# Entry and epilogue of a routed feed-forward stage: order of loads, weight split by expert, interleaved statistics

**Profiler page.** The page is one execution under the profiler, slowest core; times in us unless marked ns, Lnnn a source line. Parts: engine busy times, 40 slices in busy tenths (PEclk is TensorE's granted clock), DMA queues, the critical chain, the costliest instruction groups (busy, mean ns, idle before and its releaser), DMA issues.

```text
span 5193.6 us, 106403 instructions
## 1 busy us (share of the span) xinstructions
PE 3853.4 (74%) x27129; PEld 3044.9 (59%) x27129; DVE 4090.6 (79%) x19356; ACT 1595.8 (31%) x3181; POOL 3547.2 (68%) x3629
## 2 busy tenths in 40 slices
PE   5667777777777777775777777777777777769998
PEld 4445555555555555554555555555555555559997
DVE  5667777777777777775888888888888888868888
ACT  2323333333232323232222222222222222224443
POOL 0077777777777777775777777777777777735554
PEclk8778888888888888887777777777777777779999
DMA  4444444444444444443555555555555555533333
GB/s 128 118 118 125 122 124 121 124 121 124 122 124 122 124 121 122 123 122 93 139 142 142 143 139 144 139 143 141 141 143 141 143 142 143 139 80 88 88 93 83
DMA packets 424028, 648.49 MB, mean 125 GB/s; under 512 B 134116, under 2 KB 314236, under 8 KB 423667
## 3 DMA queue, kind: packets, MB, share of 16 engines
q0 software_dynamic: 162816, 458.71, 34.1%
q1 hardware_dynamic: 260887, 186.89, 13.0%
HBM read 562.02 MB, written 84.24 MB: 124 GB/s over the span
## 4 chain that ended last, share of the span: by engine, by line
POOL 45%; issue 25%; DVE 19%; PE 5%; DMA 4%; ACT 1%; SPq 1%; DVEq 1%; POOLq 0%; ACTq 0%
POOL G L584 45%; PE p_acc L764 3%; DMA G<-table,src_w 2%; DVE rs L354 2%; DVE rs L352 1%; DMA xg<-in_x 1%; DVE G L1378 1%; DVE stats L1578 1%; DVE rs L351 1%; DVE xg L1576 1%; ACT hs L959 1%; DVE x L1246 1%; DVE xg L1583 1%; DVE rs L1160 1%; DVE xg L1585 1%
## 5 line engine op out<-in xcount | busy, mean ns | idle before, releaser
L584 POOL DMA_INDIRECT G<-table,src_w x3392 | 3226.7, 951 | 1319.3 <-issue 1265.2
L764 PE MATMUL p_acc<-G,onehot 128*128 128x265 f32 x6784 | 2196.8, 486 | 120.2 <-DVE G L1378 110.8
L764 PEld LDWEIGHTS p_acc<-G,onehot 128*128 128x128 f32 x6784 | 1605.6, 246 | 497.6 <-DVE G L1378 116.9
L1378 DVE TENSOR_TENSOR G<-G,p_h 128x512 f32<-128x512 f32 x1696 | 1086.8, 679 | 16.4 <-DVE x L1246 10.3
L1176 DVE TENSOR_SCALAR onehot_b<-node_iota_b,dloc 128x128 bf16<-128x128 bf16 x3392 | 749.5, 265 | 0.1
L691 PE MATMUL p_st<-ident_b,onehot_b 128*128 128x128 bf16 x3392 | 306.2, 243 | 514.7 <-DVE onehot_b L1176 514.7
L942 ACT COPY hT<-p_xt 128x256 f32<-128x256 f32 x212 | 78.8, 372 | 1881.1 <-PE p_xt L715 1866.8
L691 PEld LDWEIGHTS p_st<-ident_b,onehot_b 128*128 128x128 bf16 x3392 | 223.1, 108 | 622.5 <-issue 320.8
L918 ACT COPY onehotT<-p_st 128x1024 bf16<-128x1024 bf16 x424 | 427.0, 1007 | 373.2 <-PE p_st L691 371.7
L702 PE MATMUL p_expand<-parts_q,onehotT 128*128 128x8 bf16 x10176 | 337.7, 168 | 212.3 <-ACT onehotT L918 212.3
L702 PEld LDWEIGHTS p_expand<-parts_q,onehotT 128*128 128x128 bf16 x10176 | 312.3, 103 | 238.1 <-ACT onehotT L918 230.7
(11 more groups left out here) (246 smaller groups left out, 6456.8 us busy)
## 6 DMA issues: line engine op xcount, KB each, us to landing
G<-table,src_w POOLq DMA_INDIRECT x3392
hself<-table SPq DMA_DIRECT2D x212, 132.0 KB, 2.6
table<-hout SPq DMA_DIRECT2D x106, 132.0 KB, 2.7
x_d<-x SPq DMA_DIRECT2D x106, 128.0 KB, 2.6
xn_d<-xn SPq DMA_DIRECT2D x106, 128.0 KB, 2.8
xT_d<-hT SPq DMA_DIRECT2D x106, 128.0 KB, 3.6
xres<-in_x SPq DMA_DIRECT2D x105, 128.0 KB, 2.5
G<-xT_d SPq DMA_DIRECT2D x25, 500.0 KB, 6.7
```

The lines of the kernel that those rows point to most:

```text
L584: pool.indirect_dma_start(out=G[r][:, t, 0:HWX], out_offset=None, in_=tables[l], in_offset=bass.IndirectOffsetOnAxis(ap=src_w[q][:, t:t + ...
L764: m = pe.matmul(p_acc[q][:, 0:GW], onehot[q][:, t, :], G[r][:, t, :], start=(t == 0), stop=(t == T - 1))
L1378: vec.tensor_tensor(hv, hv, p_weight[:, t0:t1, :].unsqueeze(3).to_broadcast([P, 2, HEADS, C]), ALU.mult).then_inc(s["prod_ok"], 1)
```

**Old kernel.**

| | us |
|---|---|
| median of three runs | 5199.56 (5194.74 to 5200.76) |
| profiled execution / its span | 5195.4 / 5193.6 |
| last graph block's rows issued for storing | 4582.5 |
| weights first asked for | 4592.24 |
| first feed-forward matmul | 4617.20 |
| last matmul done | 5176.4 |
| last VectorE operation done | 5189.8 |
| mean granted TensorE clock, share of full | 0.804 |

**Reference program.**

```python
def reference(x, src, dst, ...):            # x: 12500 x 256
    x = x + gnn(layernorm(x), edges, ...)   # two graph attention layers, 212500 edges
    return x + ffn(layernorm(x)[None], ...)[0]

def ffn(x, Wr, br, W1, b1, W2, b2, gamma, beta):   # 8 experts, D=256, F=512
    logits = mean(x, axis=1) @ Wr + br             # one router decision for all rows
    w = softmax(softmax(logits) * scale)
    top_w, top_i = top_k(w, 2); top_w = softmax(top_w)
    h = gelu(x @ W1[e] + b1[e])                    # for the two chosen experts
    y = h @ W2[e] + b2[e]
    out = sum_e top_w[e] * y[e]
    m, v = mean(out + x), var(out + x)
    return (out + x - m) * rsqrt(v + 1e-5) * gamma + beta
```

**Patch.** The turned inputs of chunks 0 and 1 are asked for before SyncE waits for the router's choice. Then come, per expert, the first weights with their bias (a semaphore for each expert), and after both experts the second weights and biases. ScalarE casts the first inputs before any weights, and then the first weights expert by expert; their low part is made on VectorE instead of GpSimd. TensorE waits for an expert's split when it comes to it in chunk 0, and for the second weights only before the second product. In the epilogue each bank's add is issued before the statistics of the bank ahead of it; the aggregates follow together; a Newton step has three operations instead of four; beta is added to the second residual at the start of the chunk.

```diff
# SyncE
-            sp.wait_ge(r_sel, 1)
-            for k in range(TOP_K):
-                e = sp.value_load(sel_i[0:1, k:k + 1], min_val=0, max_val=NX - 1)
-                sp.dma_start(eW1[:, k, :, :], fW1[bass.ds(e, 1), :, :]...).then_inc(r_load, 16)
-                sp.dma_start(eW2[:, k, :, :], fW2[bass.ds(e, 1), :, :]...).then_inc(r_load, 16)
-                    sp.dma_start(eb1[:, k, :], fb1[bass.ds(e, 1), :]...).then_inc(r_load, 16)
-                sp.dma_start(eb2[:, k, :], fb2[bass.ds(e, 1), :]...).then_inc(r_load, 16)
             for g in range(2):
                 load_turned(g, g)
+            sp.wait_ge(r_sel, 1)
+            expert = []
+            for k in range(TOP_K):
+                e = sp.value_load(sel_i[0:1, k:k + 1], min_val=0, max_val=NX - 1)
+                expert.append(e)
+                sp.dma_start(eW1[:, k, :, :], fW1[bass.ds(e, 1), :, :]...).then_inc(w1_in[k], 16)
+                    sp.dma_start(eb1[:, k, :], fb1[bass.ds(e, 1), :]...).then_inc(w1_in[k], 16)
+            for k, e in enumerate(expert):
+                sp.dma_start(eW2[:, k, :, :], fW2[bass.ds(e, 1), :, :]...).then_inc(r_load, 16)
+                sp.dma_start(eb2[:, k, :], fb2[bass.ds(e, 1), :]...).then_inc(r_load, 16)
             for g in range(2):
                 load_rows(g, g)
# GpSimd
-            pool.wait_ge(f_split, 1)
-            nc.gpsimd.tensor_tensor(w1_lo, eW1, w1_hi, ALU.subtract).then_inc(f_split, 1)
# TensorE
-            pe.wait_ge(r_ready, 1)
...
+                    if isinstance(c, int) and c < NH and c % FT == 0:
+                        pe.wait_ge(w1_hi_ok[c // FT], 1)
+                        pe.wait_ge(w1_lo_ok[c // FT], 1)
...
+                if isinstance(g, int) and g == 0:
+                    pe.wait_ge(r_ready, 1)
# ScalarE
-            act.wait_ge(r_load, 16 * 4 * TOP_K)
-            nc.scalar.copy(w1_hi, eW1).then_inc(f_split, 1)
...
             high_x(0, 0, 0)
+            for k in range(TOP_K):
+                act.wait_ge(w1_in[k], 32)
+                nc.scalar.copy(w1_hi[:, k], eW1[:, k]).then_inc(w1_hi_ok[k], 1)
# VectorE, entry
-            dve.wait_ge(r_load, 16 * 4 * TOP_K)
+            for k in range(TOP_K):
+                dve.wait_ge(w1_hi_ok[k], 1)
+                vec.tensor_tensor(w1_lo[:, k], eW1[:, k], w1_hi[:, k], ALU.subtract).then_inc(w1_lo_ok[k], 1)
+            dve.wait_ge(r_load, 16 * 2 * TOP_K)
# VectorE, epilogue of a chunk
-                link(vec.tensor_tensor(y[:], xng[q], eb2s[:].unsqueeze(1).to_broadcast(wide), ALU.add))
+                vec.tensor_tensor(y[:], xng[q], eb2s[:].unsqueeze(1).to_broadcast(wide), ALU.add)
+                link(vec.tensor_tensor(fx1[q][:], fx1[q][:], beta_b[:].unsqueeze(1).to_broadcast(wide), ALU.add))
+                def add(j):
+                    dve.wait_ge(f_out, g * GRP + (j + 1))
+                    return ch.do(vec.tensor_tensor(y[:, j, :], obank[j][0:NBLK, 0:D], y[:, j, :], ALU.add))
+                c = add(0)
                 for j in range(GRP):
-                    dve.wait_ge(f_out, g * GRP + (j + 1))
-                    link(vec.tensor_tensor(y[:, j, :], obank[j][0:NBLK, 0:D], y[:, j, :], ALU.add))
+                    c_next = add(j + 1) if j < GRP - 1 else None
+                    ch.after(c)
                     dve.sem_inc(f_read, 1)
-                    link(vec.bn_stats(stats[:, j, :], y[:, j, :]))
-                    dve.sem_inc(wait_here, 1)
-                    link(vec.bn_aggr(mv[:, j, :], stats[:, j, :]))
-                rsqrt(ch, mv[:, :, 1], GRP, rs, rs_i)
+                    c_stats = ch.do(vec.bn_stats(stats[:, j, :], y[:, j, :]))
+                    c = c_next
+                ch.after(c_stats)
+                dve.sem_inc(wait_here, 1)
+                for j in range(GRP):
+                    m = vec.bn_aggr(mv[:, j, :], stats[:, j, :])
+                link(m)
...
+                for _ in range(3):
+                    link(vec.tensor_tensor(t, root, root, ALU.mult))
+                    link(vec.scalar_tensor_tensor(t, t, -0.5, v, ALU.mult, ALU.mult))
+                    link(vec.scalar_tensor_tensor(root, t, 1.5, root, ALU.add, ALU.mult))
...
                 link(vec.tensor_tensor(y[:], y[:], gamma_b[:].unsqueeze(1).to_broadcast(wide), ALU.mult))
-                link(vec.tensor_tensor(y[:], y[:], beta_b[:].unsqueeze(1).to_broadcast(wide), ALU.add))
                 vec.tensor_tensor(y[:], y[:], fx1[q][:], ALU.add).then_inc(f_done, 1)
```

More of the change, by code:

```diff
@@ L334, in build @@
         f_xhi, f_xlo = sem("f_xhi"), sem("f_xlo")
+        w1_in, w1_hi_ok, w1_lo_ok = ([sem(f"{n}{k}") for k in range(TOP_K)] for n in ("w1_in", "w1_hi_ok", "w1_lo_ok"))
         xrows = x.rearrange("(b p) d -> p b d", p=NBLK)
@@ L534, in _ @@
                 load_turned(g, g)
+            sp.wait_ge(r_sel, 1)
[3 more added lines that the diff above has]
+                expert.append(e)
+                sp.dma_start(eW1[:, k, :, :], fW1[bass.ds(e, 1), :, :].rearrange("e (t p) f -> p (e t) f", p=P)).then_inc(w1_in[k], 16)
+                with nc.allow_non_contiguous_dma(reason="a bias by partition"):
+                    sp.dma_start(eb1[:, k, :], fb1[bass.ds(e, 1), :].rearrange("e (t p) -> p (e t)", p=P)).then_inc(w1_in[k], 16)
+            for k, e in enumerate(expert):
+                sp.dma_start(eW2[:, k, :, :], fW2[bass.ds(e, 1), :, :].rearrange("e (t p) n -> p (e t) n", p=P)).then_inc(r_load, 16)
+                sp.dma_start(eb2[:, k, :], fb2[bass.ds(e, 1), :].rearrange("e n -> (e n)").partition_broadcast(NBLK)).then_inc(r_load, 16)
             for g in range(2):
@@ L1572, in ffn_chunk @@
                 wide = [NBLK, GRP, D]
-                link(vec.tensor_tensor(y[:], xng[q], eb2s[:].unsqueeze(1).to_broadcast(wide), ALU.add))
+                vec.tensor_tensor(y[:], xng[q], eb2s[:].unsqueeze(1).to_broadcast(wide), ALU.add)
[4 more added lines that the diff above has]
+                c = add(0)
                 for j in range(GRP):
-                    dve.wait_ge(f_out, g * GRP + (j + 1))
-                    link(vec.tensor_tensor(y[:, j, :], obank[j][0:NBLK, 0:D], y[:, j, :], ALU.add))
+                    c_next = add(j + 1) if j < GRP - 1 else None
+                    ch.after(c)
                     dve.sem_inc(f_read, 1)
-                    link(vec.bn_stats(stats[:, j, :], y[:, j, :]))
-                    dve.sem_inc(wait_here, 1)
-                    link(vec.bn_aggr(mv[:, j, :], stats[:, j, :]))
-                rsqrt(ch, mv[:, :, 1], GRP, rs, rs_i)
+                    c_stats = ch.do(vec.bn_stats(stats[:, j, :], y[:, j, :]))
[5 more added lines that the diff above has]
+                link(m)
+                v, root, t, half_v = rs[:, 1, 0:GRP], rs[:, 0, 0:GRP], rs[:, 2, 0:GRP], rs_i[:, 0, 0:GRP]
+                link(vec.tensor_scalar(v, mv[:, 0:GRP, 1], LN_EPS, None, ALU.add))
+                link(vec.tensor_scalar(half_v, v.bitcast(I32), 1, None, ALU.logical_shift_right))
+                link(vec.tensor_scalar(root.bitcast(I32), half_v, -1.0, RSQRT_MAGIC, ALU.mult, ALU.add))
+                for _ in range(3):
+                    link(vec.tensor_tensor(t, root, root, ALU.mult))
+                    link(vec.scalar_tensor_tensor(t, t, -0.5, v, ALU.mult, ALU.mult))
+                    link(vec.scalar_tensor_tensor(root, t, 1.5, root, ALU.add, ALU.mult))
                 for j in range(GRP):
```

**Effect.** About level: a run takes 0.32% more time than it did.

| | before | after |
|---|---|---|
| median, us | 5199.72 (8 runs, 5194.74 to 5202.04) | 5216.35 (8 runs, 5213.94 to 5218.39) |
| profiled execution / its span | 5195.4 / 5193.6 | 5216.85 / 5213.8 |
| weights first asked for | 4592.24 | 4597.79 |
| from there to the first matmul | 24.96 | 6.85 |
| first matmul to last matmul done | 559.18 | 597.40 |

The ratio is 1.0032, 95% interval 1.0021 to 1.0043: slower by 16.6 us where 21.7 less was forecast. The graph layers, which the change does not touch, ended at other times in each of the eight profiles of this study (weights asked for between 4592.2 and 4602.8), so stretches are compared from that request on. There the change gives 18.1 us at the entry and 5.5 at the end, and loses 38.2 between the first and the last matmul. That is 14.6 us lost in all, near the 16.6 between the medians.

What follows compares the result with a forecast made beforehand. TensorE was taken to set the pace between the feed-forward entry and its last epilogue. Savings of 16.5 us at the entry and 5.2 at the end, 21.7 off 5199.6, gave 5178 us, 5171 to 5185 with 8 in 10.

Steps and rivals of the forecast that it cites:

- The first matmul: Feed-forward entry: first matmul near 4599.6, 17.6 us earlier; 16.5 us counted as gained there.
- the second weights: Feed-forward entry: their split on VectorE may stall TensorE for 1 or 2 us before the second product.
- The end: Last epilogue: 5.2 us saved, from root start 3.3 earlier, three root operations fewer (0.6), beta add (1.25) moved ahead.
- what is taken off VectorE in the inner chunks only lengthens its idle time: Inner chunks: TensorE, busy for all 22.00 us, sets the pace, so less VectorE work there changes no time.
- The slower case: Inner chunks: VectorE in another phase delays GpSimd's low parts, TensorE waits 1.4 us more in 25 chunks, 5213 us; slower 0.03.

**Why the prediction was wrong.**

The main cause of the 16.6 us lost is a collision of VectorE with GpSimd. The new epilogue gets VectorE's wide operations done earlier in the chunk, where GpSimd is making the low parts. Both wait for each other, GpSimd's work in a chunk grows from 12.4 to 16.1 us, TensorE waits up to 1.5 us for its last low part, and a chunk takes 23.82 us instead of 22.29. With the new epilogue alone the kernel took 5237.4 us against 5206.02 (31.4 slower), with the new entry alone 5190.59 (15.4 faster). With one wait added to the changed kernel, so that the wide operations start only in GpSimd's pause, it took 5186.25 us against 5206.02: this wait alone separates 19.8 us faster from 16.6 us slower. It also delays the row stores and loads that follow these operations, but they are not the cause: with the wide operations cut to 8 of 256 columns and the transfers still started in GpSimd's working time, a chunk took 22.29 us.

Point by point:

- The first matmul was forecast 7.4 us after the weights' request and 17.6 us earlier than before, less 1 or 2 for the second weights. It came after 6.85 instead of 24.96 us, and the second weights cost 2.28, a little more than allowed for. This step was right; the entry alone gained 15.4 of a forecast 16.5.
- The end was forecast 5.2 us shorter: 3.3 up to the start of the inverse root, by adds that no longer wait for statistics, and 1.9 behind it. From the last matmul to the end of the span it went from 17.2 to 11.8 us, with 3.5 us saved up to the root's start and 1.9 behind it. Right as well.
- The step that failed is the sentence that what is taken off VectorE in the inner chunks only lengthens its idle time, because TensorE sets the pace there. It put the inner chunks at nothing; they lost 1.53 us each. TensorE did set the pace before, but only because VectorE's wide operations happened to lie in GpSimd's pause of 9.2 us. I read busy times of 20.02 and 12.42 us out of a window of 22.00 as slack, and did not ask which operations of the two engines lie side by side. A busy time also holds such waits: in the run with the added wait VectorE was busy 17.73 us in a chunk with the same operations that kept it busy for 20.69 in the changed kernel.
- The trace of before had the sign: of its Newton operations on 4 columns, 0.16 us each in the pause, every second one took 1.1 us or more beside GpSimd, and in the first chunk, where VectorE was early, the four scales took 5.48 instead of 1.38 and the gamma product 2.16 instead of 1.22 (rows below). The same operation on the same shape took longer only where GpSimd worked beside it.
- The slower case was named, VectorE in another phase that holds up GpSimd's low parts, with 1.4 us more in each chunk and 5213 us; it was 1.53 and 5216.35. It was given a chance of 3 in 100, although these rows spoke for it.

VectorE before, first chunk, while GpSimd works (4645.52 to 4658.81):

```profile
4646.84 1.27 DVE L352 TENSOR_TENSOR rs<-rs 125x4 f32<-125x4 f32 x1
...
4652.21 5.48 DVE L1583 TENSOR_SCALAR xg<-xg,mv,rs 125x256 f32<-125x256 f32 x4
4657.72 2.16 DVE L1585 TENSOR_TENSOR xg<-xg,gamma_b 125x1024 f32<-125x1024 f32 x1
```

How the rhythm holds is shown in part. Before, VectorE's small Newton operations wait for GpSimd, which they hardly hold up (seven hidden low parts took 9.31 us beside them, 11.00 beside the wide operations after), and that wait carries the wide operations into the pause. With the serial adds put back into the changed kernel a chunk took 22.29 us again (15.5 us faster than before in all), and with the longer Newton step put back 22.31 (16.9 us faster); in both VectorE slid back in the first chunks until the wide operations lay in the pause. So either is enough to push them there; the slow chunk of 23.8 us came only with the short form of both. The early beta add was in all of these runs; what it does by itself was not tried.

Which operations hold up GpSimd the rows after also show. GpSimd beside the four scales (4660.44 to 4665.86):

```profile
4660.44 6.60 POOL L613 TENSOR_TENSOR hid_lo<-G,hid_hi 128x500 fp32r<-128x500 f32 x5 [7.35 <-ACT hid_hi L1032]
```

These five low parts of the hidden values took 1.3 us each, as before, although the scales beside them took 5.42 us instead of 1.38. Each of the four wide additions and multiplications that follow, however, cost GpSimd about 0.9 us (3.7 for the four). The adds that read a matmul's bank took 0.42 us in the pause and 0.42 beside GpSimd.

The Trainium skill, "SBUF — State Buffer", section "Who interferes with whom", says that a VectorE instruction with two inputs in SBUF contends with a GpSimd instruction that reads SBUF, that the one that comes first keeps the shared port for its whole length while the other is blocked, and that one with a single SBUF input outside the two-port modes does not contend. The traces agree with the first and the last (2.23 us instead of 1.23 for the gamma product; 0.42 either way for the adds from a bank). The second fits: beside GpSimd a pair of Newton operations, one long and one short, took 1.35 us before, about as long as one hidden low part (9.31 us for seven), as if one of each pair waited for the end of a low part. The scales read one input from SBUF and still waited (5.42 us instead of 1.38); whether they run in a two-port mode no row shows. By the same section of the Trainium skill transfers and compute engines do not contend; with the wide operations cut to 8 columns and the transfers left in GpSimd's working time, GpSimd took 12.55 us, and that agrees.

**What to carry to other kernels.**

Where operations of two engines lengthen each other, the busy share of each engine says little: lay their timelines side by side and note which operations meet. If a group's mean hides two durations (here 0.16 and 1.1 us for the same small operation), find what runs beside the longer one before shortening anything. An engine off the critical path that is made faster may start to collide; one wait that keeps its wide operations out of the other engine's working time turned 16.6 us lost into 19.8 us gained.

**What the runs showed of the hardware that was not expected.**

A very narrow VectorE operation beside GpSimd can wait about as long as a wide one (1.02 us on average for a scale on 8 columns, 1.1 for every second Newton operation on 4), yet it costs GpSimd next to nothing (12.55 us in a chunk with the narrow operations, 12.42 before); additions and multiplications on 1024 columns cost both sides about 1 us each. And two loops with nearly the same work on VectorE and GpSimd (three operations of 0.2 us apart) can settle into different rhythms that last to the end: with the four-operation Newton step VectorE drifted by over 1 us a chunk until its wide operations lay in GpSimd's pause, while the changed kernel stayed in the slow rhythm for all inner chunks.
